# Eight places instead of six for the scan's outputs and products, with the sum over states two slots later

## The edit

The rings of `H_t` and `hc` get eight tiles each; the ring of `a_t` stays at six. A named lead LD = 4 keeps the decay four slots ahead of the scan, as before. A named lag LY = 6 puts the sum over states six slots behind instead of four; the slots of taking out `y_ps`, of the gate and of its store move two later, the bank of `y_ps` counts as free two slots later at the end, and the counts that the scan, the decays and the take-out wait for follow. The SBUF area for software DMA, left at its default before, is set to 8192 bytes, which is half of it.

```diff
-RA, RH, RC = 6, 6, 6
+RA, RH, RC = 6, 8, 8
+LD, LY = 4, 6
...
-_free = ([(-10**6, None)] * 3 + [(END + 6, ("sums",))]
+_free = ([(-10**6, None)] * 3 + [(END + LY + 2, ("sums",))]
...
-    put("dve", _k * N + N + 3, "yev", _k)
-    put("pool", _k * N + N + 3, "gate", _k)
+    put("dve", _k * N + N + LY - 1, "yev", _k)
+    put("pool", _k * N + N + LY - 1, "gate", _k)
     if _k < DIRECT:
-        put("sp", _k * N + N + 7, "ystore", _k)
+        put("sp", _k * N + N + LY + 3, "ystore", _k)
...
 def exp_value(tau):
-    t = tau // 2 * 2 - 4
+    t = tau // 2 * 2 - LD
     return tau + 1 + min(max(t // 2, 0), (END - SL) // 2)
...
 def u_value(j):
-    return j + 1 + max(0, j - 2)
+    return j + 1 + max(0, j - LY // 2)
...
 def y_value(q):
-    return q + 1 + min(q + 3, END // 2)
+    return q + 1 + min(q + 1 + LY // 2, END // 2)
...
-    nc = bass.Bass("TRN2", target_bir_lowering=False)
+    nc = bass.Bass("TRN2", target_bir_lowering=False, dynamic_dma_scratch_size=8192)
...
-                if 0 <= t + 4 < END:
-                    decay(t + 4)
-                    decay(t + 5)
+                if 0 <= t + LD < END:
+                    decay(t + LD)
+                    decay(t + LD + 1)
...
-                if 0 <= t - 4 < END:
-                    y_pair((t - 4) // 2)
+                if 0 <= t - LY < END:
+                    y_pair((t - LY) // 2)
```

## The program it belongs to

```python
# x: (8, 2048, 1024). d_inner 2048, state size 16, ffn inner 4096
xn = layernorm(x)
x_ssm, z = split(xn @ W_in.T)
B, C = x_ssm @ W_B.T, x_ssm @ W_C.T              # 16 states each
dt = softplus(x_ssm @ W_dt.T + b_dt)
A = -exp(A_log)
for t in range(L):                               # per channel d and state n
    h = exp(min(dt[t] * A, 20)) * h + dt[t] * B[t] * x_ssm[t]
    y[t] = sum_n(h * C[t])
y = (y + x_ssm * D) * silu(z)
x = x + (y @ W_out.T) * sigmoid(output_gate)
xn = layernorm(x)                                # then a ternary-weight MLP
gate, up = silu(bitlinear(xn, w_gate)), bitlinear(xn, w_up)
out = x + bitlinear(gate * up, w_down)           # activations rounded to 127 steps
```

## Baseline

| | |
|---|---|
| time, median of 2 runs | 2438.38 us (2420.73 to 2456.03) |
| the profiled execution's own time | 2338.24 us |
| its span, slowest core | 2336.5 us (cores 2316.5 to 2336.5) |
| TensorE matmul busy | 1895.7 us, 81% |
| VectorE busy | 1832.4 us, 78% |
| ScalarE busy | 1542.8 us, 66% |
| GpSimd busy | 1398.2 us, 60% |
| mean granted TensorE clock of that core | 0.904 |
| scans (`H_t`), 1024 in all | median 1266 ns, starting from 74.2 to 2106.6 us |
| products (`hc`), 1024 in all | median 1156 ns |
| software DMA casts issued between 150 and 450 us | 10 + 9 + 6 |
| chain that ended last, by engine | PE 41%, DVE 19%, ACT 12%, DMA 9%, POOL 1% |

### One profiled run, no edit

How to read it: one execution, slowest core, us unless ns; L and a number is a source line. 1 busy time by engine, 2 the same in 40 slices (tenths; PEclk the granted TensorE clock), 3 DMA queues, 4 the chain that set the end, 5 groups by cost and what they waited for, 6 DMA issues and landing times.

```text
span 2336.5 us, 34843 instructions; the slowest of 8 cores (2316.5 to 2336.5 us)
## 1 busy us (share of the span) xinstructions
PE 1895.7 (81%) x9270; PEld 904.9 (39%) x9270; DVE 1832.4 (78%) x1984; ACT 1542.8 (66%) x2545; POOL 1398.2 (60%) x1207
## 2 busy tenths in 40 slices
PE   6796666764778778679898998988878988997998
PEld 2343232321333334234444444434433444443444
DVE  2778776998897578689888989888889899885451
ACT  3679997785667888687455687885446767442540
POOL 1677777775665465456776676667667767781000
PEclk9798787675799899789999999999999999998999
DMA  9959999878798565875965536455665373755443
GB/s 163 217 125 268 252 225 217 221 196 252 230 268 279 174 207 172 232 226 170 262 198 174 163 123 172 140 146 147 196 214 149 109 179 119 192 180 164 152 136 126
DMA packets 292877, 440.22 MB, mean 188 GB/s; under 512 B 157008, under 2 KB 197328, under 8 KB 292688
## 3 DMA queue, kind: packets, MB, share of 16 engines
q1 hardware_dynamic: 285632, 416.89, 60.3%
q0 software_dynamic: 7056, 21.11, 6.4%
HBM read 376.59 MB, written 80.35 MB: 196 GB/s over the span
## 4 chain that ended last, share of the span: by engine, by line
PE 41%; DVE 19%; ACT 12%; issue 10%; DMA 9%; DVEq 5%; SPq 3%; POOL 1%; ACTq 0%; POOLq 0%
DVE H_t L1442 11%; PE ps L1599 10%; PE ps L1625 6%; PE u_ps L1651 4%; PE ps L1543 4%; DMA pf<-w_u 4%; ACT a_t L1082 4%; PE y_ps L1636 4%; PE ps L1526 4%; PE ps L1611 3%; PE u_ps L1599 2%; ACT L1224 1%; PE u_ps L1625 1%; ACT pf L1185 1%; DVEq L1264 1%
## 5 line engine op out<-in xcount | busy, mean ns | idle before, releaser
L1038 POOL TENSOR_TENSOR hc<-H_t,Cb 128x512 bf16<-128x512 f32 x1024 | 1222.0, 1205 | 651.2 <-DVE H_t L1442 640.2
L1442 DVE TENSOR_TENSOR_SCAN H_t<-a_t,h_state,u_ps 128x512 f32<-128x512 f32 x1024 | 1253.1, 1264 | 108.8 <-PE u_ps L1651 84.2
L1082 ACT ACTIVATE a_t<-dtb,A_all 128x512 f32<-128x512 bf16 x1024 | 679.9, 712 | 165.3 <-DVE H_t L1442 164.5
L1651 PE MATMUL u_ps<-diag,wT 128*128 128x256 bf16 x2048 | 341.8, 294 | 208.5 <-DVE H_t L1442 205.2
L1599 PE MATMUL ps<-wF,xqF 128*128 128x512 fp8e4 x1736 | 430.4, 396 | 60.9 <-ACT gu L1157 40.3
L1636 PE MATMUL y_ps<-hc,ident 128*128 128x512 bf16 x1024 | 333.6, 410 | 95.9 <-POOL hc L1038 83.4
L1651 PEld LDWEIGHTS u_ps<-diag,wT 128*128 128x128 bf16 x2048 | 202.9, 104 | 403.8 <-issue 305.6
L1599 PEld LDWEIGHTS ps<-wF,xqF 128*128 128x128 bf16 x1736 | 172.5, 101 | 265.9 <-issue 101.9
L1526 PE MATMUL ps<-xs,wF 128*128 128x512 bf16 x1024 | 249.4, 388 | 1.0 <-ACT xs L1112 0.8
L1076 ACT COPY h_state<-H_t 128x2 f32<-128x2 f32 x384 | 72.0, 188 | 247.2 <-DVE H_t L1442 245.5
L1625 PE MATMUL ps<-wF,q2F 128*128 128x512 fp8e4 x768 | 182.6, 386 | 1.6 <-ACT wT L1134 1.5
(11 more groups left out here) (146 smaller groups left out, 1766.1 us busy)
## 6 DMA issues: line engine op xcount, KB each, us to landing
wF<-wq_s SPq DMA_DIRECT2D x192, 512.0 KB, 4.0
pf<-w_g SPq DMA_DIRECT2D x64, 512.0 KB, 10.9
pf<-w_u SPq DMA_DIRECT2D x64, 512.0 KB, 10.6
wF<-wout_s SPq DMA_DIRECT2D x64, 512.0 KB, 4.9
wF<-wdt_s SPq DMA_DIRECT2D x62, 512.0 KB, 5.9
wI<-win_s SPq DMA_DIRECT2D x81, 256.0 KB, 5.4
pf<-w_d SPq DMA_DIRECT2D x32, 512.0 KB, 5.2
xt<-x SPq DMA_DIRECT2D x28, 512.0 KB, 6.9
```

The costliest lines, as they stand in the source:

```text
L1038: gp.tensor_tensor(blk(hc, t % RC), blk(H_t, t % RH), blk(Cb, t % N), ALU.mult).then_inc(s_hc, 1)
L1082: sc.activation(blk(a_t, tau % RA), blk(dtb, k % 3), ACTF.Exp, scale=A_all[:, tau % SL:tau % SL + 1]).then_inc(s_exp, 1)
L1442: ve.tensor_tensor_scan(blk(H_t, tau % RH), blk(a_t, tau % RA), u_tile(tau), h_state[:, at:at + 1], ALU.mult, ALU.add).then_inc(s_scan, 1)
L1651: m = te.matmul(u_ps[:, at:at + 256], blk(wT[k % 3], b, 128), diag[:, dg:dg + 256], start=True, stop=True)
```

## Forecast, written ahead of the run

The scan and TensorE's own work were taken to set the pace, 1.98 us a slot, not the product. 12 us won against 2 us for later sums made 10 us less: 2428 us, range 2385 to 2452.

## Measured

New time over old: 0.9963, so close to no change.

The changed kernel takes 2336.26 us (median of 15 executions, 2330.8 to 2488.36). The kernel before, timed again beside it, takes 2345.96 us (median of 14, 2338.88 to 2473.68). The ratio is 0.9963, 95% interval 0.9951 to 0.9975: 9.7 us or 0.4% less, clear of noise and far within 2%. Both kernels had executions in which one or both dies ran at a lower clock; the 2438.38 us known at first was the median of two such executions, and the ratio leaves such executions out.

A forecast was written before the change was run, and what follows sets the result against it.

The forecast's parts named there:

- The base: Whole kernel before the change: 2438.38 us, from which the forecast took 10 us to reach 2428 us.
- the difference: Whole kernel: 12 us won against 2 us for later sums, 10 us less in sum.
- the product waits of the first chunk are slack: TensorE's sum waiting for GpSimd's products, 150 to 450 us: nearly all of 48.0 us is slack, transfers and ScalarE hold there.
- The term for what is won: TensorE's sums held by late GpSimd products, delaying u: half of GpSimd's 1% of the chain, some 23 us, won: 12 us.
- The term against the change: Sums two slots later at the end and at handovers to the output projection, which have room: 2 us lost.
- The strongest way to slower: GpSimd's 25 casts, 150 to 450 us, each wait 2 us for room: 50 us behind, 2488 us; slower by over 2%: 0.05.

## Review

### Why the prediction came out as it did

**The base was wrong, the difference right.** The forecast for eight places in the rings and the sum over states two slots later was 10 us less, within 2%, at a total of 2428 us. The difference measured 9.7 us and the ratio 0.9963, where the forecast's was 2428 / 2438.38 = 0.9957. But the total was counted from 2438.38 us, the median of two executions, although the profiled execution had taken 2338.24 us. Twelve more executions put the kernel before at 2345.96 us, and the changed one at 2336.26 us, outside the range of 2385 to 2452 us. The step that failed is the base: of two numbers 4% apart the one with a profile behind it, which granted every core a mean clock of 0.904 to 0.911, was the one to count from.

**That the product waits of the first chunk are slack held.** The forecast counted nearly all of the waits of TensorE's sum for GpSimd's products between 150 and 450 us as worth nothing. Of such waits, 44.8 us (mean of the cores) lie in slots 0 to 192. All but 2.3 us of them went, and the stage took 0.9 us less, within its noise. With the rings of eight, the old lag of four slots and u put ahead of the sum, TensorE waited only 5.1 us for products up to the last scan, and the kernel was 1.1% slower.

**The term for what is won was right in size by chance.** It was 12 us, half of GpSimd's share of the chain of waits, for a late GpSimd that holds the u back. With GpSimd's products made over half of their columns, TensorE's sums waited 26.1 us for products instead of 76.5, and the lag was worth no less: 0.9862 / 0.9919 = 0.9943, where it was worth 0.9963 with full products. The term is wrong in kind. Three stretches of slots (of 1024; the gain sums to 9.5 us between the first and the last scan, as a mean of the cores) took its room:

- **Slots 384 to 704: -7.4 us, the main part.** This is the second half of the second chunk and most of the third, where projections and the MLP share TensorE with the scan. The lag put there and nowhere else gave -5.1 us by its trace, -3.5 of it from slot 512 on, as with the whole change. Here TensorE's sum stood 8.8 us for VectorE's take-out of the group before and 4.8 us for products; both went, to 0.6 and 0. VectorE then waited 9.9 us less in all (93.7 to 83.8 us; for the up projection's tiles 19.3 to 9.1 us), though its own instructions took 2.9 us more (567.1 to 570.0 us), and TensorE stood 59.3 instead of 75.5 us at 1.2 GHz. The longest wait of before in these slots is an example: on core 1 TensorE waited from 977.7 to 985.0 us for a take-out, its clock fell to that level at 980.1 us, and it was back at 993.7 us. PE waits in these slots on core 1, before and changed:

```profile
PE u_ps L1651 <- DVE H_t L1442: 43.7, 33, 4.4
...
PE y_ps L1636 <- DVE ysum L1433: 9.2, 4, 7.4
PE y_ps L1636 <- POOL hc L1038: 5.2, 5, 1.7
```
```profile
PE u_ps L1652 <- DVE H_t L1443: 60.1, 37, 5.8
...
PE y_ps L1637 <- DVE ysum L1434: 0.6, 1, 0.6
```

- **Slots 192 to 256: -3.2 us.** The gate moved two slots, so GpSimd was no longer making products in a row when VectorE's rounding passes of the weights came, and those passes took 4.5 us less (34.6 to 30.1, all of VectorE's tensor-scalar work in these slots). VectorE was busy 120.2 instead of 125.3 us there, of a stage of 132.8 us. A kernel in which only the last sum of each group and the first of the next stood later, with take-out and gate, gave this part in full (-5.0 us) with product waits as before.
- **Slots 704 to 1023: +1.4 us.** In the last stage the program's order puts a group's last sum behind eight or more matmuls of a projection that it used to precede, and VectorE waits 17.7 instead of 6.3 us for the finished sum; it gets all of that back, mostly at u and at the up projection, and its waits sum to 63.5 us in both kernels. What grew is its own instructions, from 523.3 to 524.9 us (tensor-tensor work from 10.7 to 12.3 us). But with half products they got shorter with the lag (519.3 to 517.7 us), and it still lost 2.1 us there, so the cause of this loss is open.

**The main cause stated outright:** the gain comes from the lag, not from the larger rings or the smaller area (those alone: 0.9999), and from the lag as a new placement of sums and take-outs in the engines' order, not as slack for a late GpSimd. Between the first and the last scan VectorE is busy 1714.4 us before and 1714.9 us after, and its waits of over 0.15 us fall from 293.5 to 284.1 us; 9.9 us less of waits, the main part, lies in slots 384 to 704. That this part is made there is shown for 3.5 of its 7.4 us. That it needs the whole lag is what two half changes say: with seven of the eight sums of a group later, and its last sum, take-out and gate as before, the ratio was 1.0012; with only the last sum of a group and the first of the next later, with take-out and gate, it was 1.0010, and VectorE's waits in slots 384 to 704 stayed at 92.5 us. Each of the two has an unevenness of its own. What the regained clock adds is open. With matmuls of zeros in TensorE's pauses of slots 384 to 512 the old lag took 300.4 us there, and 301.7 without, though the time at 1.2 GHz fell from 57.6 to 32.0 us; the new lag took 297.0 us without them and 300.4 with them. So less time at the lower clock alone did not bring the gain, but the matmuls filled the pauses too.

**The term against the change was fair in size.** 2 us had been set for later sums at the end and at the handovers to the output projection. Behind the last scan nothing was lost (229.9 and 229.6 us), and the last stage of the scan lost 1.4 us, from a cause that no run pins down.

**The strongest way to slower did not come.** Had GpSimd waited for room for its casts in the halved area, the kernel was to take 2488 us. With the area halved and everything else as before the ratio was 0.9999, queue q0 moved the same 7056 packets, and the waits ahead of GpSimd's casts summed to 51.7 us against 50.6 us before (means of the cores). The Trainium skill, SBUF — State Buffer, section SBUF size: 192, 224, or 256?, names this area as the reserve for descriptors of GpSimd's transfers, 16 KiB of a partition; no run here tried less than half of it.

### What to carry to other kernels

A wait that a deeper ring removes is worth only what the next wait leaves of it: here 74 us of TensorE's waits for products went, and 88 us of its waits for the scan came. When a stage of a pipeline is moved by a slot or two, look less at the slack it gives and more at what its results and its neighbours now stand behind: compare the starts of the same scan, slot by slot, in both traces, since a net of 0.4% was made of -7.4, -3.2 and +1.4 us, and then the busy time and the waits of the engine that scans in each stretch. And where the profiled execution and a median of two timed ones lie 4% apart, take the base of a forecast from the profiled one, or let the range reach both.

### What the runs showed of the hardware that was not expected

One and the same pass of VectorE over 128x1024 f32 took 0.72 us at the least and up to 3.20 us while GpSimd made products of two SBUF tiles in a row, and that one ended 0.56 us after them. Halving GpSimd's products shortened VectorE's tensor-scalar and tensor-tensor work between the first and the last scan from 179.1 and 36.9 to 157.6 and 28.5 us, together 29.9 us, and the kernel by 0.8%; the scan itself, with its input in PSUM, stayed at 1292.7 and 1292.8 us (means of the cores). The Trainium skill, SBUF — State Buffer, section Who interferes with whom, says that a VectorE instruction in a 2-port mode, or one with two SBUF inputs while GpSimd reads SBUF, and a GpSimd instruction contend for a shared pair of ports: the first to start holds it for the whole instruction, and the other blocks. The trace agrees for the pass that waited, and adds that it was held through more than one product: it started 0.74 us into three products in a row of 3.38 us together and took 2.45 us longer than the 0.75 us of the round before it.

The clock was the other surprise: 111 matmuls of zeros, put into TensorE's pauses, added to 300 us in which TensorE was busy for 240, made them no longer with the old lag (301.7 us without, 300.4 us with), while the time at the lower clock fell by 25.6 us. With the new lag the same matmuls took 15.4 us off the time at the lower clock, and the stage went from 297.0 to 300.4 us. In this stage, time at the lower clock was no measure of the time lost to it.
